# The attention convolution as sixteen 32x32 tiles, with its streams moved in that layout

### What is the reference?

```python
fs = out                                    # a 1x1 convolution, 32 channels
cm = jnp.max(out, axis=1, keepdims=True)
ca = jnp.mean(out, axis=1, keepdims=True)
att = lax.conv_general_dilated(jnp.concatenate([cm, ca], axis=1), convout_w, (1, 1), 'SAME', dimension_numbers=DN)  # 2 -> 32 channels, 7x7
att = att + convout_b[None, :, None, None]
return jax.nn.sigmoid(att) * fs             # and then x = x + that
```

### What does the change do?

The weights stay 32 x 32 for each quarter and column shift (`wa`), and the widened `w` is gone. Each matmul takes one quarter's 32 partitions (row group) and writes one row pair h to 32 output partitions (column group), so that a pass has 64 matmuls in place of 16. The output partition is now (row pair, channel) and the free dimension (quarter, 512), and x3, fs and y are moved in this layout: four transfers each per pass, to 32 partitions each, in pieces of 512 elements.

```diff
@@ -1429,21 +1429,29 @@
         sb = lambda n, s: mem.enter_context(nc.sbuf_tensor("at_" + n, s, F32))
         rows = sb("rows", [P, 4, RA, MW])
         x_in, f_in, a = sb("x_in", [P, 4, AE]), sb("f_in", [P, 4, AE]), sb("a", [P, 2, AE])
-        w = sb("w", [P, 4, P])
-        wa, quarter = sb("wa", [P, 4, C]), sb("quarter", [P, Q])
+        wa = sb("wa", [P, 4, C])
+        bias = sb("bias", [P, 1])
         ps = mem.enter_context(nc.psum_tensor("at_ps", [P, 2, 4, 512], F32))
         sem = lambda n: phase_sem(nc, mem, ("at_" + n))
-        zeroed, small, widened, conved, sig, scaled, done = sem("zeroed"), sem("small"), sem("widened"), sem("conved"), sem("sig"), sem("scaled"), sem("done")
+        zeroed, small, conved, sig, scaled, done = sem("zeroed"), sem("small"), sem("conved"), sem("sig"), sem("scaled"), sem("done")
+        passed = sem("passed")
         r_full, xf_full = [sem(f"r_full{i}") for i in range(4)], [sem(f"xf_full{i}") for i in range(4)]
         y_out = [sem(f"y_out{i}") for i in range(4)]
         plane = MAPW * 2 * MAPW
-        part = lambda v, b, k: v[b].rearrange("c (q r) w -> (c q) (r w)", q=Q)[:, k * AE:(k + 1) * AE]
+        def part(v, b, k, h):
+
+            return v[b].rearrange("c (q r) w -> c q (r w)", q=Q)[:, :, k * AE + h * 512:k * AE + (h + 1) * 512]
+
+        def band(tile, k, h):
+
+            return tile[32 * h:32 * h + 32, k % 4, :].rearrange("p (q n) -> p q n", q=Q)
+
         with nc.Block() as block:
             @block.sync
             def _(sp):
                 sp.wait_ge(zeroed, 1)
                 n = 1
-                sp.dma_start(quarter[:, :], io["quarter_att"]).then_inc(small, 16)
+                sp.dma_start(bias[:, :], bass.AP(io["att_b"].tensor, 0, [[0, Q], [1, C], [1, 1]])).then_inc(small, 16)
                 for q in range(Q):
                     for p in range(4):
                         for s in range(2):
@@ -1460,33 +1468,39 @@
                                 sp.dma_start(rows[32 * q + s:32 * q + s + 31:2, k % 4, :, :],
                                              bass.AP(maps.tensor, b * plane + (QR * q + k * RA) * 2 * MAPW + s,
                                                      [[MAPW, 16], [2 * MAPW, RA], [1, MW]])).then_inc(r_full[k % 4], 16)
-                        sp.wait_ge(y_out[k % 4], b * (4 * NT) + 16 * (k // 4 + 1))
-                        sp.dma_start(x_in[:, k % 4, :], part(x3, b, k)).then_inc(xf_full[k % 4], 16)
-                        sp.dma_start(f_in[:, k % 4, :], part(fs, b, k)).then_inc(xf_full[k % 4], 16)
+                        sp.wait_ge(y_out[k % 4], b * (16 * NT) + 64 * (k // 4 + 1))
+                        for h in range(4):
+                            sp.dma_start(band(x_in, k, h), part(x3, b, k, h)).then_inc(xf_full[k % 4], 16)
+                            sp.dma_start(band(f_in, k, h), part(fs, b, k, h)).then_inc(xf_full[k % 4], 16)
 
             @block.tensor
             def _(pe):
-                pe.wait_ge(widened, 4)
+                pe.wait_ge(small, 16 * 29)
                 pe.sem_inc(conved, 4)
                 with pe.Fori(0, NB) as b:
                     for k in range(NT):
-                        pe.wait_ge(r_full[k % 4], b * (32 * NT) + 128 * (k // 4 + 1))
-                        pe.wait_ge(sig, b * NT + k + 1)
-                        for h in range(4):
-                            for p in range(4):
-                                last = nc.tensor.matmul(ps[:, k % 2, h, :].rearrange("p (r w) -> p r w", w=W), w[:, p, :],
-                                                        rows[:, k % 4, 2 * h:2 * h + 2, 2 * p:2 * p + W], start=(p == 0), stop=(p == 3))
+                        wait_alone(pe, r_full[k % 4], b * (32 * NT) + 128 * (k // 4 + 1), passed)
+                        wait_alone(pe, sig, b * NT + k + 1, passed)
+
+                        for p in range(4):
+                            for h in range(4):
+                                for q in range(Q):
+                                    last = nc.tensor.matmul(ps[32 * h:32 * h + 32, k % 2, q, :].rearrange("p (r w) -> p r w", w=W),
+                                                            wa[32 * q:32 * q + 32, p, :],
+                                                            rows[32 * q:32 * q + 32, k % 4, 2 * h:2 * h + 2, 2 * p:2 * p + W],
+                                                            start=(p == 0), stop=(p == 3), tile_position=(32 * q, 32 * h))
                         last.then_inc(conved, 1)
 
             @block.scalar
             def _(act):
                 act.sem_inc(sig, 2)
                 for out in y_out:
-                    act.sem_inc(out, 16)
+                    act.sem_inc(out, 64)
 
                 def store(b, k):
                     act.wait_ge(done, b * NT + k + 1)
-                    act.dma_start(part(y, b, k), x_in[:, k % 4, :]).then_inc(y_out[k % 4], 16)
+                    for h in range(4):
+                        act.dma_start(part(y, b, k, h), band(x_in, k, h)).then_inc(y_out[k % 4], 16)
 
                 def image(b, first):
                     for k in range(NT):
@@ -1496,29 +1510,25 @@
                             store(b - 1, NT - 1)
                         act.wait_ge(conved, b * NT + k + 5)
                         act.wait_ge(scaled, b * NT + k + 1)
-                        act.activation(a[:, k % 2, :], ps[:, k % 2, :, :].rearrange("p h n -> p (h n)"), ACT.Sigmoid,
-                                       bias=t["bias_att"][:, 0:1]).then_inc(sig, 1)
+                        act.activation(a[:, k % 2, :], ps[:, k % 2, :, :].rearrange("p q n -> p (q n)"), ACT.Sigmoid,
+                                       bias=bias[:, 0:1]).then_inc(sig, 1)
 
                 image(0, True)
                 with act.Fori(1, NB) as b:
                     image(b, False)
                 store(NB - 1, NT - 1)
                 for out in y_out:
-                    act.wait_ge(out, NB * (4 * NT) + 16)
+                    act.wait_ge(out, NB * (16 * NT) + 64)
 
             @block.vector
             def _(dve):
                 dve.memset(wa[:, :, :], 0.0).then_inc(zeroed, 1)
-                dve.wait_ge(small, 16 * 29)
-                for p in range(4):
-                    dve.tensor_tensor(w[:, p, :].rearrange("p (o q) -> p o q", q=Q), wa[:, p, :].unsqueeze(2).to_broadcast([P, C, Q]),
-                                      quarter[:, :].unsqueeze(1).to_broadcast([P, C, Q]), ALU.mult).then_inc(widened, 1)
                 dve.sem_inc(scaled, 2)
                 with dve.Fori(0, NB) as b:
                     for k in range(NT):
                         n = b * NT + k
                         dve.wait_ge(sig, n + 3)
-                        dve.wait_ge(xf_full[k % 4], b * (8 * NT) + 32 * (k // 4 + 1))
+                        dve.wait_ge(xf_full[k % 4], b * (32 * NT) + 128 * (k // 4 + 1))
                         dve.tensor_tensor(f_in[:, k % 4, :], a[:, k % 2, :], f_in[:, k % 4, :], ALU.mult).then_inc(scaled, 1)
                         dve.wait_ge(scaled, n + 3)
                         dve.tensor_tensor(x_in[:, k % 4, :], x_in[:, k % 4, :], f_in[:, k % 4, :], ALU.add).then_inc(done, 1)
```

### What does the profiler show before the change?

The page is one execution under the profiler, slowest core; times in us unless marked ns, Lnnn a source line. Parts: engine busy times, 40 slices in busy tenths (PEclk is TensorE's granted clock), DMA queues, the critical chain, the costliest instruction groups (busy, mean ns, idle before and its releaser), DMA issues. The chain is left out here.

```text
span 12400.6 us, 119088 instructions
## 1 busy us (share of the span) xinstructions
PE 10369.1 (84%) x36250; PEld 4340.7 (35%) x36250; DVE 9276.6 (75%) x10612; ACT 3372.6 (27%) x2892; POOL 122.9 (1%) x149
## 2 busy tenths in 40 slices
PE   8778678888887888788888777777789999899999
PEld 4533233333332333333333322222234444344444
DVE  7567699999998999999999855555578788333333
ACT  4210044444443111112111111111145555111111
POOL 0011100000000000000000000000000000000000
PEclk9889899999998999999999899999999999999999
DMA  9599888888886544434344399999965555899998
GB/s 320 186 308 349 261 209 220 220 223 228 229 229 193 173 131 134 131 129 135 131 130 134 121 283 284 283 271 277 279 195 183 178 183 182 245 306 308 307 306 289
DMA packets 1665811, 2753.65 MB, mean 222 GB/s; under 512 B 707555, under 2 KB 1241126, under 8 KB 1607078
## 3 DMA queue, kind: packets, MB, share of 16 engines
q1 hardware_dynamic: 1455782, 2056.83, 58.4%
q10 hardware_dynamic: 173056, 549.52, 11.5%
q0 software_dynamic: 36608, 143.15, 3.1%
HBM read 1921.32 MB, written 827.86 MB: 222 GB/s over the span
## 5 line engine op out<-in xcount | busy, mean ns | idle before, releaser
L1189 PE MATMUL dw_ps<-dw_tile,dw_diag 128*32 128x510 f32 (+1 forms) x12288 | 1482.1, 633 | 465.5 <-DVE dw_tile L1147 324.3
L1477 PE MATMUL at_ps<-at_rows,at_w 128*128 128x512 f32 x4096 | 1760.9, 593 | 38.2 <-DMA at_rows<-maps 38.2
L712 PE MATMUL ve_ps<-ve_S,keep_w_dir 128*128 128x512 f32 x2048 | 1143.3, 642 | 493.0 <-DVE ve_S L698 488.8
L1147 DVE TENSOR_SCALAR dw_tile<-dw_tile,dw_mean_b 96x1024 f32<-96x1024 f32 x1024 | 700.7, 745 | 809.8 <-DMA dw_tile<-x 809.8
L687 DVE TENSOR_TENSOR_SCAN ho_S<-ho_gate,ho_xn 128x1024 f32<-128x1024 f32 x512 | 1141.4, 2271 | 92.7 <-ACT ho_xn L919 48.5
L687 DVE TENSOR_TENSOR_SCAN ve_S<-ve_gate,ve_xn 128x1024 f32<-128x1024 f32 x512 | 1145.4, 2279 | 70.0 <-ACT ve_xn L807 55.1
L1522 DVE TENSOR_TENSOR at_f_in<-at_a,at_f_in 128x2048 f32<-128x2048 f32 x128 | 293.4, 2292 | 1185.2 <-ACT at_a L1499 1185.2
L693 DVE TENSOR_TENSOR_SCAN ho_M<-ho_gate,ho_S 128x1024 f32<-128x1024 f32 x512 | 1145.3, 2279 | 6.0 <-DVE ho_S L690 5.3
L693 DVE TENSOR_TENSOR_SCAN ve_M<-ve_gate,ve_S 128x1024 f32<-128x1024 f32 x512 | 1145.3, 2279 | 0.1
L712 PE MATMUL ho_ps<-ho_S,keep_w_dir 128*128 128x512 f32 x2048 | 1145.0, 643 | 0.0
L1477 PEld LDWEIGHTS at_ps<-at_rows,at_w 128*128 128x128 f32 x4096 | 775.2, 189 | 1023.3 <-issue 1023.3
(11 more groups left out here) (160 smaller groups left out, 10799.2 us busy)
## 6 DMA issues: line engine op xcount, KB each, us to landing
dw_tile<-x SPq DMA_DIRECT2D x768, 512.0 KB, 16.0
ve_gate<-gates SPq DMA_DIRECT2D x518, 512.0 KB, 5.6
at_rows<-maps SPq DMA_DIRECT2D x1024, 131.0 KB, 8.8
sp_xin<-x SPq DMA_DIRECT2D x128, 1024.0 KB, 7.9
iv_xin<-x SPq DMA_DIRECT2D x128, 1024.0 KB, 13.4
x<-iv_xin POOLq DMA_DIRECT2D x128, 1024.0 KB, 9.0
ve_img<-x SPq DMA_DIRECT2D x64, 2048.0 KB
pb<-ve_img SPq DMA_DIRECT2D x64, 2048.0 KB, 11.2
```

The lines of the kernel that those rows point to most:

```text
L712: nc.tensor.matmul(out, w_pos[:, first + d, :], S[:, d, e], start=(d == 0 and extra is None), stop=False)
L1147: last = dve.tensor_scalar(part, part, mean_b[:, u, j:j + 1], None, ALU.subtract)
L1189: last = nc.tensor.matmul(o[:, :, w0:w1], diag[:, u, 3 * j + dx, :], tile[:, k % 4, j, 2 * h:2 * h + 2, w0 + dx - 1:w1 + dx - 1], start=(i ...
L1477: last = nc.tensor.matmul(ps[:, k % 2, h, :].rearrange("p (r w) -> p r w", w=W), w[:, p, :], rows[:, k % 4, 2 * h:2 * h + 2, 2 * p:2 * p + ...
```

### How long did it take before?

| | us |
|---|---|
| median of three runs | 12415.67 (12401.14 to 12509.2) |
| the profiled execution, its span | 12400.6 |
| TensorE busy, whole span | 10369.1 (84%) |
| VectorE busy | 9276.6 (75%) |
| ScalarE busy | 3372.6 (27%) |
| the chain that ended last: the attention stage's matmuls (L1477) | 14% of the span |

### Did it help?

The edit cost 2.4% of the run time.

The changed kernel takes 12727.33 us (median of 4 runs, 12717.0 to 12741.19) against 12420.8 us before: ratio 1.0239, 95% interval 1.0206 to 1.0273. It is slower, by 306.5 us.

The account below looks back on a forecast made before the run. TensorE was taken to bound the attention stage only just, with the DMA engines right behind; after the change 539 MB at 282 GB/s take 1913 us against 1761, a loss of 150 us, giving 12565 us, range 12330 to 12840.

Parts of the forecast that it names:

- TensorE's saving would be hidden: Attention stage: nearly all TensorE gains is hidden by transfers, whose two main queues fill 94.6% of the DMA engines.
- sixteen tiles run at once: Attention matmuls: 128 records a pass on a sixteenth of the array each, all sixteen tiles together, 3.4 us instead of 13.7.
- The forecast's slower rival: Attention matmuls: at the depthwise stage's 121 ns a record, 16384 records take 1976 us; clearly less was expected.
- the transfers' rate of 282 GB/s: Attention stage transfers: 539 MB at 282 GB/s take 1913 us against 1761, so the kernel loses 150 us.
- the nearest case: Depthwise stage: loads also to 32 partitions, in 4 KB pieces, with full queues (80.7% and 19.2%) moving only 279 GB/s.
- The raise: Attention transfers: 282 GB/s rather than 279, as the rows stay unchanged and the depthwise stage pauses at each image.
- its rival in which they fall to 250 GB/s: Attention transfers: 2 KB pieces fall to 250 GB/s, and the kernel ends near 12810 us.
- The strongest way to the other side: Attention transfers: packets cost only by bytes, rate rises to 323 GB/s; the stage takes 1669 us, the kernel 12320 us.

### Why the direction was right and the size wrong

**The main cause.** The changed kernel loads and stores x3, fs and y in transfers that reach 32 neighbouring partitions, and loads of that kind ran at half the rate: 204 GB/s in a stretch of loads alone, with the DMA engines full (106.1%), where the same loads over 128 partitions ran at 421. With the same transfers put on every fourth partition instead of 32 neighbours, and nothing else changed, the kernel took 12458.9 us in place of 12727.3. That is 268 us of a loss of 306, and it leaves a ratio to the kernel before of 1.0019 (0.9996 to 1.0041). The cause is which partitions a transfer reaches. It isn't how many: 32 spread ones were fast. It isn't the size of the pieces: with 8 KB pieces to 32 neighbours the kernel took 12732.8 us. And it isn't the number of transfers: with 2 KB pieces over all partitions, in four transfers and in one, it took 12503.1 and 12496.9 us. The spread moved loads and stores together; the packets tell them apart. From 32 neighbours to 32 spread partitions, a 2 KB packet of the loads went from 162 ns to 84 at the median, and one of the stores stayed at 84.

Why loads to 32 neighbours are slow no run shows. The traces show the rates alone: 204 GB/s among 32 neighbours, 421 over all 128 partitions, and 368 when the 32 are every fourth of the 128.

**That TensorE's saving would be hidden: right.** The forecast said that TensorE bounds the stage only just, with the DMA engines 94.6% full behind it. Matmul time fell from 1760.9 to 845.7 us, and the wait for the rows rose from 38.2 to 1253.7. Even with the loads spread over every fourth partition, and so fast again (368 GB/s in a stretch), the kernel took 12458.9 us, no less than before.

**That sixteen tiles run at once: right, but at half the clock.** The forecast had 3.4 us a pass at the full clock. A pass's 128 records took 6.6 us (845.7 us over 128 passes). The granted clock fell to 0.50 (the trace shows 0.50 and 1.00 alone) while TensorE waited some 10 us a pass for the rows; in the two passes from 11504 to 11528 us it was still there when the matmuls began and back at 1.00 only for their last part. Over the stage it averaged 0.69. The lower clock does not show in the time: the chain that ended last has no TensorE in it. The forecast's slower rival, 121 ns a record as in the depthwise stage (an earlier stage, a 3x3 convolution of each channel), would have been 15.5 us a pass, and fell.

**The step that failed: the transfers' rate of 282 GB/s.** The forecast took the depthwise stage as the nearest case, since its loads too go to 32 partitions at a time. It read 279 GB/s there, raised it to 282, and came to a loss of 150 us. The attention stage ran at 259 GB/s and the loss was 306.5 us. That the transfers would get slower was right; how much slower was not, and the loss came out at half of its size. The raise had the wrong sign, but was small: at 279 GB/s the 539 MB would take some 1930 us in place of 1913. Nor would the load queue priced alone have been enough. In the depthwise stage it moved 292.11 MB in 1400 us, 209 GB/s; at that rate the 405 MB of all passes' loads (345.09 MB in 109 passes before) would take 1940 us, 180 more than the 1761 that the forecast started from.

What is missing in either price is a further fall: after the change the load queue moved 349.34 MB in 1800 us, 194 GB/s, or 3.18 MB in the 16.4 us of each of 110 passes, where a pass took 13.8 before. The fall lies in the loads. Divided by its share of the DMA engines, the load queue moved 259 GB/s in the depthwise stage (80.7%) and 219 after (88.6%), the store queue 362 (19.2%) and 354 (18.1%). So the depthwise stage was not as near a case as it looked. Why its loads moved faster no run shows: it has pieces of 4 KB, stores from all 128 partitions, and no rows, which are a third of the loaded bytes here and go to 16 partitions a transfer. A clue stood in the kernel before: the rows, 16 partitions among 32 neighbours, ran at 200 GB/s there already.

The forecast also blamed the 2 KB pieces in part, and its rival in which they fall to 250 GB/s came nearest to the measured rate, but not for its reason. Among 32 neighbours, 2 KB and 8 KB pieces took the same, 12727.3 and 12732.8 us. With the old 128 partitions, 2 KB pieces were faster than 8 KB ones, 12503.1 and 12496.9 us against 12583.0.

**The strongest way to the other side didn't come.** It had the transfers, freed from TensorE's pace, rise to all of the engines' time and 323 GB/s, for 12320 us. With the old moves and the sixteen tiles the kernel took 12583.0 us, at 277 GB/s, slower than before by 1.1%. Two things show in its trace. The packets took longer: those of the rows 84 ns on average against 71 before, the 8 KB ones of the loads 374 against 358, so that the queues' shares fell only from 94.6% to 93.0% while the rate fell from 306 GB/s to 277. And there are gaps: the load queue ran nearly dry at the end of an issue of rows in which SyncE sat 6.4 us, ahead of the next load of x3. The kernel before has issues of rows as long (up to 6.1 us from 11000 to 12000 us), so the long issue alone is no cause. The next lines are the DMA view of the kernel with the old moves, 11508 to 11510 us:

```profile
DMA packets 34, 0.14 MB, mean 71 GB/s; under 512 B 8, under 2 KB 18, under 8 KB 18
...
q10 hardware_dynamic: 19, 0.10, 11.8%
q1 hardware_dynamic: 15, 0.04, 8.3%
```

Why the transfers, moved as before, were slower here (277 GB/s against 306), where TensorE no longer set the pace, stays open. The kernel before with a quarter of its matmuls, and no tiles, took anything from 12235.3 to 12554.1 us, its profiled run, one of the longest, with 279 GB/s and gaps of the same kind (97 GB/s from 11521 to 11523 us); so that run came to it without the tiles, but what decides between the two ends was not found.

### What carries over to other kernels?

When a layout is chosen for TensorE's tiles, price the transfers in it by which partitions one transfer reaches: 32 neighbours halved the load rate here (204 GB/s against 421), while 32 partitions spread by four kept most of it (368), and pieces of 2 KB in place of 8 KB cost nothing (12503.1 and 12496.9 us against 12583.0 over 128 partitions). Price each DMA queue by its own bytes and time, as a sum over queues can hide that one of them is slow (the depthwise stage's 279 GB/s was 259 for the load queue and 362 for the store queue, each divided by its share); but that alone would have moved this forecast only from 150 us to 180, of a loss of 306. So check first that the case taken for the price has the same transfers. Look at what stands right behind the bound engine before making it faster: here the DMA engines stood at 94.6%, and the kernel before with a quarter of its attention matmuls took 12487.1 us in the median. That share is no hard limit, though: the best of its ten runs, 12235.3 us, was 185 us faster than before, more than the 97 us that 5.4% of a stage of 1799 us would be.

### What did the runs show of the hardware that was not expected?

- Pieces of 2 KB moved no slower than pieces of 8 KB: 291 against 277 GB/s, with one transfer of each stream a pass over 128 partitions in both (the 2 KB pieces lie 32 bytes apart in SBUF).
- The load queue's share of the DMA engines did not tell its rate: it was 106% at 204 GB/s and 103% at 421 GB/s.
- Loads to every fourth partition, 32 in all, ran at 368 GB/s, nearer to the 421 over all 128 than to the 204 among 32 neighbours.
- Stores from 32 neighbours showed no such slowing: a 2 KB packet took 84 ns at the median, as from 32 spread partitions, while one of the loads took 162 and 84.
- With less work for TensorE and the same transfers, ten runs of one kernel spread over 319 us (12235 to 12554 us), where the kernel before spread over 114 in the same comparison.
